# A hybrid block on one core: the recurrent stage and both stage borders joined, and a norm dealt over four tiles

### What does this kernel compute?

```python
x = L0_attn_a_x                                   # 8 x 512 x 128, float32
x = x + mamba_block(layernorm(x))                 # stage m
x = x + ffn(layernorm(x))                         # stage t0
x = x + decayed_attention(layernorm(x))           # stage a
x = x + ffn(layernorm(x))                         # stage t1, the weights of t0

def mamba_block(x):
    xn = rmsnorm(x, norm_w)
    z, xBC, dt = split(xn @ in_proj_W)
    xBC = silu(causal_conv(xBC, conv_W) + conv_b)     # 4 taps
    dt, A = softplus(dt + dt_bias), -exp(A_log)
    # state = state * exp(dt * A) + dt * x B^T;  y = state C + D * x   (4 heads, 128 states)
    m = rmsnorm(y * silu(z), gnorm_w)
    return x + concat(m, xn @ zero_W, cumsum(xn @ one_W)) @ fusion_W

def ffn(x):                                       # twice: DEPTH = 2
    q, k, v = split(shift_token(x) @ wqkv)            # 8 heads of 64
    q, k = rotary_xpos(l2norm(q) * q_scale, l2norm(k) * k_scale)
    x = x + local_attention(q, k, v) @ wo             # windows of 64, one back
    h = layernorm(shift_token(x)) * ln_g + ln_b
    a, g = split(h @ w1 + b1)
    return x + (a * gelu(g)) @ w2 + b2
```

### Which lines change?

Five things are changed.

- The first two tiles of t0 are prepared by instructions among the last tiles of stage m, and those of t1 among the last heads of stage a. The two meetings there are replaced by waits on single semaphores. The norm ahead of each of them runs one sequence earlier. Buffers that now live at the same time are moved apart.
- At the start four small loads move from SyncE's queue to ScalarE's, the statistics of the later 24 tiles move ahead of the scaling of the weights, and GpSimd's RMS factors of those tiles move behind the first step sizes.
- In stage m the silu of the convolved columns is split into the first tile and the other three, and the table load of the exponential moves behind the first copy.
- Inside the first local attention of t0 and t1 the norm of a later sequence is dealt over four tiles: statistics, gathering, two scalings, two scalings. Before, statistics and gathering were in tile 1 and four scalings in tile 3.
- In the feed-forward rounds the second product moves ahead of the normalising in the first round, and the scalings for stage a move behind the addition.

The diff, cut to its core:

```diff
+        def first_x(pe, q):
+            for j in range(TPS):
+                pe.wait_ge(y_in[j], (48 if j else 32) * (q + 1))
+                nc.tensor.transpose(bank[1][:, j * P:(j + 1) * P], yq[:, j, :], ident).then_inc(xT_done, 1)
+
+        def first_qk(pe, q, j):
+            if j == 0:
+                pe.wait_ge(attn_w, (q // B + 1) * (16 * ATTN_LOADS))
+                pe.wait_ge(hT_ready, 4 * q + TPS)
+            for i in range(2):
+                pe.wait_ge(rot_done, 8 * q + 2 * j + i + 1)
+                nc.tensor.matmul(bank[i][:, :], hT[:, j * P:(j + 1) * P], wqkv[:, i * INNER:(i + 1) * INNER],
+                                 start=True, stop=True).then_inc(qk_done, 1)
+
+        def first_v(pe, q, j):
+            pe.wait_ge(v_ready, 4 * q + j + 1)
+            nc.tensor.matmul(bank[2][:, :], hT[:, j * P:(j + 1) * P], wqkv[:, 2 * INNER:3 * INNER],
+                             start=True, stop=True).then_inc(v_done, 1)
+
+        def first_squares(act, q, j):
+            n = 4 * q + j
+            for i in range(2):
+                act.wait_ge(qk_done, 2 * n + i + 1)
+                if i == 0:
+                    act.wait_ge(ss_done, n + 1)
+                nc.scalar.activation(sq[:, i, :], bank[i][:, :], ACT.Square).then_inc(sq_done, 1)
+
+        def first_copy_v(act, q, j):
+            act.wait_ge(v_done, 4 * q + j + 1)
+            nc.scalar.activation(V[:, j, :], bank[2][:, :], ACT.Copy).then_inc(v_ready, 1)
+
+        def first_take(dve, q):
+            dve.wait_ge(xT_done, 4 * q + 2 * TPS)
+            for j in range(TPS):
+                nc.vector.tensor_copy(hT[:, j * P:(j + 1) * P], bank[1][:, j * P:(j + 1) * P]).then_inc(hT_ready, 1)
+
+        def first_rotate(dve, q, j):
+            if j == 0:
+                dve.wait_ge(tab_ready, 6 * (q // B + 1))
+            for i in range(2):
+                at = 2 * j + i
+                dve.wait_ge(sq_done, 8 * q + 2 * j + i + 1)
+                dve.wait_ge(roped_done, 8 * q + 2 * j + i + 1)
+                nc.vector.tensor_tensor(straight[:, at, :].rearrange("p (h d) -> p h d", d=DH),
+                                        bank[i][:, :].rearrange("p (h d) -> p h d", d=DH),
+                                        bc(rope[:, j, i, 0, :], 1, H), ALU.mult)
+                src = bank[i][:, :].rearrange("p (h u d) -> p h u d", u=2, d=DH // 2)[:, :, ::-1, :]
+                dst = turned[:, at, :].rearrange("p (h u d) -> p h u d", u=2, d=DH // 2)
+                nc.vector.tensor_tensor(dst, src, bc(rope[:, j, i, 1, :].rearrange("p (u d) -> p u d", u=2), 1, H),
+                                        ALU.mult).then_inc(rot_done, 1)
+            n = 4 * q + j
+            flat = norm[:, 2 * j:2 * j + 2, :].rearrange("p i h -> p (i h)")
+            dve.wait_ge(roped_done, 2 * n + 2)
+            nc.vector.tensor_reduce(flat, sq[:, :, :].rearrange("p i (h d) -> p (i h) d", d=DH), AX.X, ALU.add).then_inc(ss_done, 1)
+            dve.wait_ge(ss_done, n + 2)
+            nc.vector.tensor_scalar(flat, flat, 1e-24, None, ALU.max).then_inc(clip_done, 1)
+
+        def rope_table(i):
+            half = DH // 2
+            nc.gpsimd.tensor_tensor(rope[:, :, i, 0, :], rope_base[:, :, i, 0, :], bc(qk_scale[:, i, :], 1, TPS),
+                                    ALU.mult).then_inc(tab_ready, 1)
+            for u in range(2):
+                at, frm = slice(u * half, (u + 1) * half), slice((1 - u) * half, (2 - u) * half)
+                nc.gpsimd.tensor_tensor(rope[:, :, i, 1, at], rope_base[:, :, i, 1, at], bc(qk_scale[:, i, frm], 1, TPS),
+                                        ALU.mult).then_inc(tab_ready, 1)
 
...
                 if l == 0:
-                    begin_x(q0)
                     if call == 0:
-                        prepare_pe(pe)
-                    pe.wait_ge(attn_w, (l + (call * DEPTH + 1)) * (16 * ATTN_LOADS))
-                    pe.wait_ge(zeros_done, call + 1)
-                    if call == 0:
-                        pe.wait_ge(wT_copied, 1)
-                    for j in range(2):
-                        begin_qk(q0, j)
-                        project_v(q0, j, False)
+                        pe.wait_ge(mixed, 4 * B + 1)
+                    else:
+                        pe.wait_ge(aexp_done, 64 * B + TURN_BANKS)
+                        pe.wait_ge(ao_ready, 4 * B + 1)
                     qk_transpose(q0, 0)
                     for i in range(2):
                         project_qk(q0, 2, i)
+                    pe.wait_ge(zeros_done, call + 1)
+                    if call == 0:
+                        pe.wait_ge(lt_ready, 4 * B + 1)
+                        pe.wait_ge(mm_ready, 4 * B + 1)
+                        pe.wait_ge(fuse_added, 4 * B + 1)
+                    else:
+                        pe.wait_ge(aout_added, B)
...
-                    if call == 0:
-                        prepare_act(act)
-                    for j in range(2):
-                        squares(q0, j)
-                        copy_v(q0, j)
...
-
+            norm_sums(dve, s, slot, count)
+            norm_gather(dve, n, slot, count)
+
...
+                    if norm_more and j == 0:
+                        norm_sums(dve, s + 2, FIRST)
                     if norm_more and j == 1:
-                        norm_stats(dve, LN_START + LN_STEPS * NORM[call] + 2 + s, s + 2, FIRST)
-                    if norm_more and j == 3:
-                        norm_apply(dve, LN_START + LN_STEPS * NORM[call] + 2 + s, s + 2, FIRST)
+                        norm_gather(dve, LN_START + LN_STEPS * NORM[call] + 2 + s, FIRST)
+                    if norm_more and j > 1:
+                        norm_apply(dve, LN_START + LN_STEPS * NORM[call] + 2 + s, s + 2, FIRST, range(2 * j - 4, 2 * j - 2))
...
+                    if s == 0:
+                        ff_stats(q + 2, odd)
+                        ff_product(q, 1, odd)
                     if s < B - 2:
-                        if s == 0:
-                            ff_stats(q + 2, odd)
                         ff_normalize(q + 2, odd)
-                    if decayed and s in (3, 5):
-                        norm_apply(dve, n, s // 2 - 1, 4 * (s // 2 - 1))
-                    ff_product(q, 1, odd)
+                    if s:
+                        ff_product(q, 1, odd)
                     if new and s == B - 1:
                         square_sums(q1, 0)
                     if s:
                         ff_add(s - 1, q - 1, bank[7 if odd else 0], not new)
+                    if decayed and s in (3, 5):
+                        norm_apply(dve, n, s // 2 - 1, 4 * (s // 2 - 1))
...
-                    if norm_more and j == 2:
+                    if norm_more and j == 1:
                         norm_rstd(pool, LN_START + LN_STEPS * NORM[call] + 2 + s, FIRST)
...
+                    if not more and h == 14:
+                        pe.wait_ge(scaled_done, 64 * B + SCORE_BANKS)
+                        first_x(pe, SEQS)
+                    if not more and h == 15:
+                        first_qk(pe, SEQS, 0)
...
+            first_v(pe, SEQS, 0)
             untranspose(B - 1, 3)
+            first_qk(pe, SEQS, 1)
             out_transpose(B - 1, False, False)
+            first_v(pe, SEQS, 1)
             out_project(B - 1)
...
+            first_squares(act, SEQS, 0)
             copy_oT(B - 1, 3)
+            first_copy_v(act, SEQS, 0)
+            first_squares(act, SEQS, 1)
             copy_out(B - 1)
+            first_copy_v(act, SEQS, 1)
...
             divide(B - 1, 2)
+            first_take(dve, SEQS)
+            first_rotate(dve, SEQS, 0)
             divide(B - 1, 3)
+            first_rotate(dve, SEQS, 1)
...
+            pool.wait_ge(attn_w, (DEPTH + 1) * (16 * ATTN_LOADS))
+            rope_table(0)
+            rope_table(1)
+            transformer_zeros(pool)
...
             norm_stats(dve, 1, 0, 0, FIRST)
             for s in range(2):
                 norm_apply(dve, 1, s, 4 * s)
+            dve.wait_ge(x_in[1], 16)
+            norm_stats(dve, 2, 2, FIRST, NT - FIRST)
             dve.wait_ge(fold_w, 16 * FOLD_LOADS)
             dve.wait_ge(mamba_w, 16 * MAMBA_LOADS)
+            dve.wait_ge(mamba_v, 16 * VECTOR_LOADS)
 
             nc.vector.tensor_scalar(a_neg, a_neg, A_LOG_MAX, None, ALU.min).then_inc(m_clip, 1)
             for i in range(2):
                 last = nc.vector.tensor_scalar(fusion[:, i, :], fusion[:, i, :], gnorm[:, i:i + 1], None, ALU.mult)
             last.then_inc(m_clip, 1)
-            dve.wait_ge(x_in[1], 16)
-            norm_stats(dve, 2, 2, FIRST, NT - FIRST)
-            dve.wait_ge(m_folded, 3)
-            nc.vector.tensor_scalar(a_neg, a_neg, -1.0, None, ALU.mult).then_inc(m_clip, 1)
 
...
-                if j == 0:
-                    pe.wait_ge(xc_ready, q + 1)
+                if j < 2:
+                    pe.wait_ge(xc_ready, 2 * q + j + 1)
...
+                    if q == B - 1 and j == 0:
```

(118 more changed lines are left out.)

21 lines of the change are left out of this document (6 added, 15 removed).

### What did one profiled run look like?

One profiled execution on the slowest core, in us unless ns is written; L12 is line 12 of the kernel. 1 busy time (PEld: TensorE's weight loads), 2 busy tenths in 40 slices (PEclk: granted clock), 3 DMA queues, 4 the chain that ended last, 5 costly groups with the idle time before them and its releaser, 6 DMA issues. The chain is left out here.

```text
span 2280.7 us, 54552 instructions
## 1 busy us (share of the span) xinstructions
PE 2155.9 (95%) x19760; PEld 1486.3 (65%) x19760; DVE 1617.2 (71%) x3905; ACT 1477.0 (65%) x4122; POOL 1680.1 (74%) x1712
## 2 busy tenths in 40 slices
PE   5989879999899999889999999998999989999989
PEld 4767647777567777556666565664777756777765
DVE  5777668878567777567777777675878756777755
ACT  3655448888458888526656565655888854888852
POOL 5777779988258888348877787776989834888842
PEclk8999979999999999999999999999999999999999
DMA  4000011112111122121111121101111211111211
GB/s 116 1 1 1 1 26 43 26 40 48 46 30 35 37 46 46 44 66 43 55 53 35 47 57 54 40 21 27 31 34 43 46 44 30 33 37 40 50 27 49
DMA packets 121371, 88.42 MB, mean 39 GB/s; under 512 B 85560, under 2 KB 102160, under 8 KB 118800
## 3 DMA queue, kind: packets, MB, share of 16 engines
q1 hardware_dynamic: 119248, 82.70, 14.9%
q10 hardware_dynamic: 1856, 2.23, 0.4%
HBM read 30.38 MB, written 8.39 MB: 17 GB/s over the span
## 5 line engine op out<-in xcount | busy, mean ns | idle before, releaser
L1477 POOL TENSOR_SCALAR store<-store 128x512 f32<-128x512 f32 x512 | 349.9, 696 | 106.9 <-DVE store L1407 105.3
L1407 DVE CUSTOM_DVE_ANT_0 store<-bank,store 128x512 f32<-128x512 f32 x512 | 335.5, 689 | 119.0 <-PE bank L1259 66.8
L1367 ACT ACTIVATE store<-bank 128x512 f32<-128x512 f32 x512 | 286.7, 601 | 200.7 <-PE bank L1268 197.7
L772 ACT ACTIVATE store<-bank,store 128x128 f32<-128x128 f32 x1024 | 363.7, 376 | 69.2 <-DVE store L914 69.1
L1064 POOL TENSOR_TENSOR store<-store 128x512 f32<-128x512 f32 x256 | 321.3, 1277 | 113.1 <-DVE store L901 111.8
L1070 POOL TENSOR_TENSOR store<-store 128x16 f32<-128x16 f32 x128 | 372.8, 2912 | 28.2 <-DVE store L910 28.2
L1268 PEld LDWEIGHTS bank<-store 128*128 128x128 f32 x2048 | 239.2, 141 | 133.4 <-ACT store L1367 75.8
L1268 PE MATMUL bank<-store 128*128 128x128 f32 x2048 | 297.6, 276 | 0.1
L523 PE MATMUL bank<-store 128*128 128x512 f32 x512 | 266.9, 608 | 5.3 <-DVE store L889 4.8
L1079 POOL TENSOR_TENSOR store<-store 128x512 f32<-128x512 f32 x256 | 261.8, 1044 | 10.0
L914 DVE TENSOR_REDUCE store<-bank 128x4 f32<-128x512 f32 x256 | 165.0, 686 | 126.7 <-PE bank L559 126.7
(11 more groups left out here) (206 smaller groups left out, 4444.0 us busy)
## 6 DMA issues: line engine op xcount, KB each, us to landing
store<-store SPq DMA_DIRECT2D x256, 128.0 KB, 2.4
store<-parts SPq DMA_DIRECT2D x96, 192.0 KB
parts<-store SPq DMA_DIRECT2D x16, 384.0 KB, 3.4
store<-store SPq DMA_DIRECT2D x128, 32.0 KB
store<-store SPq DMA_DIRECT2D x128, 31.8 KB
store<-store SPq DMA_DIRECT2D x32, 127.0 KB
store<-in_L_ffn_wqkv_dram SPq DMA_DIRECT2D x4, 768.0 KB, 4.2
out_dram<-store SPq DMA_DIRECT2D x8, 256.0 KB, 2.5
```

Of the source, the lines that this page charges most:

```text
L772: last = nc.scalar.activation(prob[:, e, b, :], bank[3 + e][:, b * P:(b + 1) * P], ACT.Exp, bias=nmax[:, e, b:b + 1], accum_out=psums[:, h ...
L1367: nc.scalar.activation(AT[:, h % 4, c, :], bank[SCORE_BANKS + (64 * q + 4 * h + c) % TURN_BANKS][:, :], ACT.Exp, scale=-1.0).then_inc(aexp ...
L1407: nc.vector.tensor_tensor_reduce(out=S[:, h % 4, t, :], in0=bank[(64 * q + 4 * h + t) % SCORE_BANKS][:, :], in1=decay[:, off:off + L], sca ...
L1477: nc.gpsimd.tensor_scalar(s_, s_, -1.0, amax[:, h % 4, t:t + 1], ALU.mult, ALU.add).then_inc(shifted_done, 1)
```

### How long did it take before?

| what | value |
|---|---|
| median of three runs | 2281.88 us (2281.45 to 2284.24) |
| the profiled execution, its span | 2282.51 us, 2280.7 us |
| TensorE matmul busy | 2155.9 us (95%) |
| VectorE, ScalarE, GpSimd busy | 1617.2, 1477.0, 1680.1 us |

### Did it help?

New time over old: 0.9856, so faster.

The changed kernel takes 2250.05 us (median of four runs, 2245.52 to 2252.23) against 2281.83 us for the kernel before in the same rounds: 0.9856 of the time before, 95% interval 0.9843 to 0.9868. The profiled execution took 2245.52 us, the fastest of the four; its span is 2243.7 us, against 2280.7 us before.

A forecast was written before the change was run, and what follows sets the result against it. The prediction took TensorE to bound the long stretches (2155.9 of 2280.7 us busy), so only its waits could give time back. The terms 6 + 6 + 8 + 9 + 3 made 32 us, so 2250 us, range 2238 to 2266.

The forecast's parts named there:

- the start: Before the first recurrent tile: earlier statistics and GpSimd's power of 4.20 us off the path, less some, gain 6 us.
- the split silu: In the eight sequences of stage m: TensorE's waits for ScalarE's silu, 11.0 us together, shrink; 6 us gained.
- the border from m to t0: First border, 18.0 us from last VectorE operation to first transposition of normalised queries: 10 us left, 8 us gained.
- The dealt norm: Inside the first local attention: dealing the norm over four tiles may win 3 of 12.4 us of waits on GpSimd.
- the border from a to t1: Second border, 13.6 us from last VectorE operation to first transposition of normalised queries: 5 us left, 9 us gained.
- Its first term: At the start, on VectorE: the statistics move about 6 us forward.

### Why the total was right and its shares were not

The kernel went from 2281.83 to 2250.05 us, and 2250 us were forecast. The main cause of the gain is the joined border from stage a to t1: with that border and its norm put back the kernel took 2262.17 us, 12.1 us more, and 12.4 us more in that stretch of the trace. After it come about 8 us of reordering in the feed-forward (by the stretches of the traces; 5.3 us by the medians), 6.9 us at the start and 5 to 6 us from the split silu. One step of the forecast failed outright: the border from m to t0, priced at 8 us, gave nothing. The dealt norm was priced 2 us too high, the border from a to t1 3 us too low, and the reordering of the feed-forward not at all. That these misses nearly cancel is luck.

- **The start, 6 us forecast.** Right in size. With the old order of loads, statistics and powers the first silu of the gates came at 42.5 us instead of 35.6: 6.9 us. Its first term was too large: the statistics of the later tiles were to move about 6 us forward and moved 3.3 (18.88 to 15.60 us), as they then wait 3.16 us for x. The loads, the statistics and the power were not put back one by one.
- **The split silu, 6 us forecast.** Right in size. A sequence of stage m took 30.74 us with the silu in one piece and 29.88 us with it split and the table load moved, both at full granted clock: 0.86 us a sequence, some 5 to 6 us over all of them (an estimate, 0.86 times six or seven; the medians differ by 4.4 us). The reason was half told. The forecast saw the wait for the silu go; of the 1.06 us a sequence (at full clock) 0.67 came back as a wait for GpSimd, and a later wait of TensorE for VectorE fell from 1.63 to 1.16 us. Together that is the 0.86. On ScalarE the work that needs no exponential table, the convolution's beginning, copies and a square, now runs 1.3 us earlier ahead of the table load, while the exponentials stand where they stood. The Trainium skill, page "ScalarE: Activation LUTs", section "What ACT_TABLE_LOAD costs", gives about 1283 ns for a load and 2.66 us for a whole switch with a drain. By the trace the load takes 1.28 us, and the next activation follows it within 0.02 us, so no drain is seen here, and 1.3 us is what the move was worth to the instructions ahead of it.
- **The border from m to t0, 8 us forecast.** This step failed. With this border and its norm put back the kernel took 2246.76 us, no more than the changed kernel. The forecast left some microseconds for the longer tail of stage m; the tail, from the last silu of the gates to the last addition, grew by 14.9 us (33.7 us with the old border and the norm ahead of t0 left at its earlier place, 48.6 us joined). Behind the last addition the joining saved only 13.1 us. The norm ahead of t0, moved one sequence forward to make the joining possible, cost that sequence 3.4 us (32.6 instead of 29.2 us) and gave 2.7 us back at the end of the stage.

The tail grew because each engine runs its instructions here in the order of its program, so inserted work that has to wait holds up the old stage behind it. TensorE's waits for the normalised columns (L1757) add up to 9.2 us there, against 2.6 us with the old border and the early norm. The timeline of the changed kernel in the last tiles of stage m shows it:

```profile
267.95 3.09 PE L479 MATMUL bank<-store 128*128 128x512 f32 x4 [1.84 <-DVE store L502]
...
270.82 0.85 PE L1720 MATMUL bank<-store 128*128 128x128 f32 x3
...
280.36 0.69 DVE L511 TENSOR_TENSOR store<-bank,store 128x512 f32<-128x512 f32 x1 [2.35 <-POOL store L531]
...
284.09 0.42 DVE L1974 TENSOR_TENSOR store<-bank,store 128x256 f32<-128x256 f32 x1
...
285.29 0.44 PE L1757 MATMUL bank<-store 128*128 128x128 f32 x2 [3.67 <-DVE store L1993]
```

The first projections of t0 (L479) wait 1.84 us and then run 3.09 us, and only then come the transposes of the last recurrent tile (L1720). The first turning (L511) waits 2.35 us for its table on GpSimd, and the four turnings with their sums keep the mixing of the last tile (L1974) back until 284.09, though TensorE had ended its products at 279.9. Behind it VectorE normalises the columns of the tile before, and for these TensorE waits 3.67 us. The Trainium skill says the same of the queues (page "TensorE: Matmul & The Clock Gate", section "Architectural detail: the array is 16× 32×32, not 1× 128×128": ScalarE and VectorE are strict first in, first out), and the trace agrees: L1974 starts only when the turnings are through.

- **The border from a to t1, 9 us forecast.** Right in mechanism, too small in size. The forecast left 5 us between the end of stage a and the first transposition of normalised queries. None were left: the transposition starts at 1541.92, ahead of the stage's last addition at 1544.39. The engines of stage a have little left to do at its end, GpSimd above all, which before the change sat idle for 12.5 us ahead of its first instruction of t1; so the inserted work fills gaps. The gap had a second price that the forecast left out: from the last scaled scores of stage a to the first maxima of t1 TensorE's mean granted clock was 0.85 before the change, 0.90 with this border put back and 1.00 with it joined. From the last scaled scores to the last addition the tail grew by 5.3 us (12.9 to 18.2), and the first maxima still come 12.4 to 13.8 us sooner.
- **The dealt norm, 3 us forecast.** Too large: with the norm undealt the first attention took 0.3 us more in t0 and 0.5 in t1. Those waits of TensorE on GpSimd that do not lie at a border did not shrink: 12.4 us before, and 14.6 after with what is left at the borders. They were not the norm's.
- **The feed-forward order, not priced.** This was the omission: the sum had no term for it. In the second feed-forward of t0 the changed kernel needs 79.9 us, with the old order 85.7, and in the last of t1 75.5 against 77.7. The longest wait of TensorE for such a product in that feed-forward, 3.74 us, stood in its first round, where VectorE normalised ahead of the product; with the product first it is 0.38. Later, before the change, VectorE's four scalings for stage a (L881, 2.04 us) stood ahead of a product for which TensorE waited:

```profile
976.07 2.04 DVE L881 TENSOR_SCALAR store<-store 128x128 f32<-128x128 f32 x4 [0.86 <-POOL store L875]
978.03 0.74 DVE L987 SCALAR_TENSOR_TENSOR store<-bank,store 128x512 f32<-128x512 f32 x1
...
978.92 1.96 PE L650 MATMUL bank<-store 128*128 128x512 f32 x4 [2.86 <-DVE store L987]
```

After it the product comes first:

```profile
959.74 0.74 DVE L1062 SCALAR_TENSOR_TENSOR store<-bank,store 128x512 f32<-128x512 f32 x1
...
961.00 1.75 DVE L953 TENSOR_SCALAR store<-store 128x128 f32<-128x128 f32 x4
```

The waits of TensorE for these products, 16.6 us in eight, longest 3.7, stood in the list of waits before the change; they are 9.8 us now and 16.7 us with the old order.

What stays open is the exact price of the first border. In the medians the kernel with it and its norm put back is 3.3 us faster, but the intervals of the two ratios, 0.9822 to 0.9854 and 0.9843 to 0.9868, overlap. In the traces the joining loses 1.85 us from the last silu to the first maxima: 54.62 us with the old border and the norm early, at a mean granted clock of 0.81, and 56.47 us at 0.79 joined. The clock alone does not explain it, as two other traces with the joined border took 55.8 and 55.9 us at 0.88 and 0.85. But that old border stands in one trace only. What is shown is that the joining gave none of the 8 us. Inserting the same work at other places of the tail was not tried.

### What carries over to other kernels?

In this kernel joining two stages paid where the engines of the old stage run dry before its end, as at the end of stage a. Where the tail is a chain that goes round all engines, as in stage m, inserted instructions that wait delayed that chain, and the gap behind the stage turned into a longer stage. Before pricing a joined border, look at which engines idle in the tail without being waited for. And price each reordering in a diff, however small, from the list of waits: here moving two kinds of instructions from ahead of waited-for products took those waits from 16.6 to 9.8 us and gave about 8 us.

### What did the runs show of the hardware?

The same code in the same kernel takes two lengths for a sequence of stage m. In the trace of the changed kernel two sequences with the same instructions on TensorE take 29.89 us at a granted clock of 1.00 (all of the stretch at 2.4 GHz) and 31.54 us at 0.95 (part of it at 1.2 GHz), so 1.65 us more, most of which are TensorE's own (29.34 us busy against 27.67). How many sequences fall to 0.95 changes between traces of kernels with the same code there: one in this trace, two in each of the traces with the second border and with the feed-forward order put back, and none in the one with the first border put back and the norm early. That is up to 3.3 us without any change in the code, and may be part of the spread of the four runs (6.7 us). A lower mean need not cost time: the sequence with the early norm took 32.56 us at 0.95 and at 1.00, of which TensorE was busy for 28.36 and 26.78. The two lengths are the reason why parts of a few microseconds are read here at equal clock and in their own stretch rather than from medians.

The gap at the border from a to t1 cost clock as well as idle time. From the last scaled scores to the first maxima TensorE was busy for 25.70 of 34.13 us at a mean granted clock of 0.85 before the change, and for 19.80 of 20.30 us at 1.00 with the border joined.
